# Feed-forward attention: the second turned P is copied ahead of the v bias, the logits go behind the second q, and the norms' four small operations read constant columns

## The chip, the core and the metric

The kernel runs on 1 core of one Trainium2 chip. The metric is the device time of one execution in microseconds. Before the change three runs gave a median of 2551.06 us (2548.21 to 2552.83).

## What is computed

Three sublayers follow one another on x, 8 x 1024 tokens of 256 channels: half a feed-forward block, a causal attention, and the same half feed-forward block again. The change lies in the feed-forward block, which holds an attention of its own over groups of 16 tokens, two layer norms and a routed mixture of 8 experts:

```python
def _mha(x, w, b, ow, ob):            # 4 heads, over 16 tokens at a time
    qkv = x @ w.T + b
    ...
    scores = jnp.einsum('nhld,nhmd->nhlm', q, k) / np.float32(np.sqrt(HD))
    attn = jax.nn.softmax(scores, axis=-1)
    o = jnp.einsum('nhlm,nhmd->nhld', attn, v).transpose(2, 0, 1, 3).reshape(L, N, D)
    return o @ ow.T + ob
y1 = _ln(x + _mha(x, in_proj_w, in_proj_b, out_proj_w, out_proj_b), ln1_g, ln1_b)
y2 = _ln(y1 + _moe(y1, wg, w1, b1, w2, b2), ln2_g, ln2_b)
...
x = x + 0.5 * _L0_ffn_ref(_layernorm(x, axis=-1), ...)
x = x + _L0_attn_ref(_layernorm(x, axis=-1), ...)
x = x + 0.5 * _L0_ffn_ref(_layernorm(x, axis=-1), ...)
```

## The kernel before

The order of the work is written out by hand for each engine, and semaphores tie the engines together. `ffn_attention` runs twice, in the first and the last stage of the kernel. Each time it goes over NG = 16 groups of 4 x 128 tokens, and each engine has a `body(n, u)` for group n; u is n modulo 2 and picks one of two buffers. The bodies are software pipelined: while group n is in its softmax and output, the q and k of group n + 1 are projected and group n + 2 is loaded and normalised.

What each engine does in a body, as far as the change and the prediction's steps touch it:

- **TensorE** (`tensor`): `project_qk(n+1, i)` (L420, four of them, all into one PSUM bank), `transpose_p(n, t)` (L457, four token tiles, all into one bank), `weigh_v(n, t)` (L467), `project_v` (L432) and `project_out` (L482), which share two PSUM banks, `scores` (L447), `transpose_x` (L403). `weigh_v(n, 1)` waits for the copied turned P of tile 1 (`s_pTsb`) and for the copied output of tile 0 (`s_osb`). `project_v(n+1, 0)` writes the banks that `y_out(n, 0)` reads, so it waits for that (`s_res`).
- **VectorE** (`vector`): `y_out` (L704, L706) adds the output projection to the residual and to the logits' second part, `y_stats` (L646 to L656) and `x_stats` (L631 to L641) make the two norms' mean and variance, `pT_out(n, t)` (L683) copies the turned P out of PSUM, `v_out` (L696) adds the v bias, `q_out` (L689) the q bias, `own_scores` (L662 to L668) and `normalise` (L673 to L677) are the softmax, `logits_out` (L713) scales the 8 router logits of each of the group before's 4 token tiles, four operations of 128x8.
- **ScalarE** (`scalar`): the norms' scaling (L541, L550), copies out of PSUM (`o_out`, L582), the scores' seed (L557), which waits for `own_scores`.
- **GpSimd** (`gpsimd`), in this order in each body: `spread(n, 2)` (L836), `y_rstd` (L801, L803), `x_ahead(n+2)` (L826), `spread(n, 3)` (L836), `x_rstd` (L792, L794), `x_bias(n+1)` (L819), `y_scale` (L807), `y_shift` (L812), `spread(n+1, 0)` and `spread(n+1, 1)`. L826, L819, L807 and L812 are passes over 128x1024 elements that read and write SBUF.

The end of the two statistics on VectorE reads (the y one is the same with its own names, L655 and L656):

```python
nc.vector.tensor_scalar(xnm[:, :], xmv[:, :, 0], -1.0, None, ALU.mult)                       # L640
nc.vector.tensor_scalar(xve[:, :], xmv[:, :, 1], EPS, None, ALU.add).then_inc(s_xve, 1)      # L641
```

All small buffers of the stage are pieces of one large SBUF tile (`wide`), so the profile shows them under one name, ffn_xs.

Of the kernel before, what the change touches and what calls it, by code (L numbers as in the profile page):

```python
# [17 lines left out]
ALU = mybir.AluOpType  # L18
# [3 lines left out]
P = 128  # L22
B, T, C = 8, 1024, 256
# [3 lines left out]
GT = 4  # L27
GW = GT * P
NG = TILES // GT
EPS = 1e-5  # L30
FH = 4
FD = C // FH
NE = 8
# [101 lines left out]
def prepare(core, d, relrow):  # L135
    nc = core.nc
# [13 lines left out]
    core.ffn_qk_b = core.keep("ffn_qk_b", [P, 4])  # L150
    core.attn_qk_b = core.keep("attn_qk_b", [P, 4])
    core.mhalf = core.keep("mhalf", [P, GT])
    core.gate_row = core.keep("gate_row", [P, NE])
    core.own = core.keep("own", [P, 16])
    core.b1T = core.keep("b1T", [P, NE * FB])
# [2 lines left out]
    with Phase(core, "const") as ph:  # L158
# [12 lines left out]
        s_pool, s_dve, s_ident, s_tps, s_tsb, s_linesb = (  # L171
            ph.sem(x) for x in ("pool", "dve", "ident", "tps", "tsb", "linesb"))
# [12 lines left out]
        @block.sync  # L185
        def _(sp):
            with nc.allow_non_contiguous_dma("small transposed loads"):
                sp.dma_start(embT[:, :], d["L0_attn_rel_emb"].rearrange("b h -> h b")).then_inc(s_emb, 16)
                sp.dma_start(core.ffn_qk_b[:, :], d["L0_ffn_in_proj_b"][0:2 * C].rearrange("(j p) -> p j", p=P)).then_inc(s_rows, 16)
                sp.dma_start(core.attn_qk_b[:, :], d["L0_attn_b_attn"][0:2 * C].rearrange("(j p) -> p j", p=P)).then_inc(s_rows, 16)  # L190
            for k, (name, at, n) in enumerate((("L0_ffn_in_proj_w", 0, 6), ("L0_ffn_out_proj_w", 6, 2),
                                               ("L0_attn_W_attn", 8, 6), ("L0_attn_W_proj", 14, 2))):
                sp.dma_start(wraw[:, at:at + n, :], d[name].rearrange("(m p) c -> p m c", p=P)).then_inc(s_w[k], 16)
            sp.dma_start(b1raw[:, :], d["L0_ffn_b1"].rearrange("e (k p) -> (e k) p", p=P)).then_inc(s_b1, 16)
            sp.wait_ge(s_linesb, 2)
            sp.dma_start(relrow, line[:, :, :]).then_inc(s_line, 16)
            sp.wait_ge(s_line, 16)
            sp.wait_ge(s_rows, 16 * 11)

        @block.gpsimd  # L200
        def _(pool):
            nc.gpsimd.memset(core.ident[:, :], 0.0).then_inc(s_pool, 1)
            nc.gpsimd.memset(core.ones[:, :], 1.0).then_inc(s_pool, 1)
            pool.wait_ge(s_pool, 2)
            nc.gpsimd.affine_select(out=core.ident[:, :], in_=core.ident[:, :], compare_op=ALU.not_equal, fill=1.0,
                                    base=0, pattern=[[-1, P]], channel_multiplier=1).then_inc(s_ident, 1)
            nc.gpsimd.affine_select(out=core.before[:, :], in_=core.ones[:, :], compare_op=ALU.is_gt, fill=0.0,
                                    base=0, pattern=[[1, P]], channel_multiplier=-1).then_inc(s_pool, 1)
            nc.gpsimd.iota(col[:, :], pattern=[[1, P]], base=P, channel_multiplier=-1).then_inc(s_ident, 1)

            nc.gpsimd.memset(core.mhalf[:, :], -0.5).then_inc(s_pool, 1)

        @block.vector
        def _(dve):
# [70 lines left out]
def ffn_attention(core, ph, lend, x, rows, logits, first, tables, early_loads):  # L285


    nc = core.nc
    xg = x.rearrange("(p t) c -> p (t c)", p=P)
    rowsg = rows.rearrange("(p t) c -> p t c", p=P)  # L290
    wide, kv, xs, ys, back = lend
    CN = C + NE
# [3 lines left out]
    prob = wide.take(2, FH, P)  # L296
    oT = wide.take(KB, GW)
    res = wide.take(GT, C)
    lg = wide.take(GT, NE)
    probT = wide.take(FH * P)  # L300
    wback = wide.take(KB, C)
    cols = wide.take(6)
# [4 lines left out]
    xst, xmv, xve, xrs, xnm, xnb = (wide.take(GT, 6), wide.take(GT, 2), wide.take(GT), wide.take(GT), wide.take(GT),  # L307
                                    wide.take(GT))
    yst, ymv, yve, yrs, ynm, ynb = (wide.take(GT, 6), wide.take(GT, 2), wide.take(GT), wide.take(GT), wide.take(GT),
                                    wide.take(GT))  # L310
# [20 lines left out]
    pairv = core.ps[:, VA:VA + 2, :]  # L331
# [295 lines left out]
    def vector(dve):  # L627
        def x_stats(n, u):
            dve.wait_ge(s_load[u], (n - u) * 8 + 16)
            for t in range(GT):  # L630
                ins = nc.vector.bn_stats(xst[:, t, :], xin[:, u, t, :])  # L631
            ins.then_inc(s_xst, 1)
            wait_apart(dve, s_xst, n + 1)
            if not under(n, 1):
                dve.wait_ge(s_xnb, n)
            for t in range(GT):
                ins = nc.vector.bn_aggr(xmv[:, t, :], xst[:, t, :])
            ins.then_inc(s_xmv, 1)
            dve.wait_ge(s_xmv, n + 1)
            nc.vector.tensor_scalar(xnm[:, :], xmv[:, :, 0], -1.0, None, ALU.mult)  # L640
            nc.vector.tensor_scalar(xve[:, :], xmv[:, :, 1], EPS, None, ALU.add).then_inc(s_xve, 1)  # L641

        def y_stats(n):
            dve.wait_ge(s_res, 2 * n + 2)
            for t in range(GT):
                ins = nc.vector.bn_stats(yst[:, t, :], res[:, t, :])  # L646
            ins.then_inc(s_yst, 1)
            wait_apart(dve, s_yst, n + 1)
            if not under(n, 1):
                dve.wait_ge(s_ynb, n)  # L650
            for t in range(GT):
                ins = nc.vector.bn_aggr(ymv[:, t, :], yst[:, t, :])
            ins.then_inc(s_ymv, 1)
            dve.wait_ge(s_ymv, n + 1)
            nc.vector.tensor_scalar(ynm[:, :], ymv[:, :, 0], -1.0, None, ALU.mult)  # L655
            nc.vector.tensor_scalar(yve[:, :], ymv[:, :, 1], EPS, None, ALU.add).then_inc(s_yve, 1)  # L656

        def own_scores(q):
            dve.wait_ge(s_sps, q + 1)
# [19 lines left out]
        def pT_out(n, t):  # L679
            dve.wait_ge(s_pTps, 4 * n + t + 1)  # L680
            if not (under(n, 1) and t < 1):
                dve.wait_ge(s_ops, 4 * n + t)
            nc.vector.tensor_copy(probT[:, :], bank[PT]).then_inc(s_pTsb, 1)  # L683

        def q_out(n, u, j):
            dve.wait_ge(s_qkps, 4 * n + QK_ORDER.index(j) + 1)
            if not under(n, 2):
                dve.wait_ge(s_sps, 2 * n - 2)
            nc.vector.tensor_scalar(qT[:, u, j, :], bank[QK], core.ffn_qk_b[:, j:j + 1], FD ** -0.5,  # L689
                                    ALU.add, ALU.mult).then_inc(s_qsb, 1)  # L690

        def v_out(n, u, h):
            dve.wait_ge(s_vps, 2 * n + h + 1)
            if not under(n, 2):
                dve.wait_ge(s_ops, 4 * n - 4)
            nc.vector.tensor_tensor(vv[:, u, 2 * h:2 * h + 2, :], pairv[:, :, 0:CN],  # L696
                                    over(core.rows["ffn_v"][:, :], 2, 1), ALU.add).then_inc(s_vsb, 1)

        def y_out(n, u, h):
            dve.wait_ge(s_yps, 2 * n + h + 1)  # L700
            dve.wait_ge(s_xres, n + 1)
            if not under(n, 1):
                dve.wait_ge(s_yn, n)
            nc.vector.tensor_tensor(res[:, 2 * h:2 * h + 2, :], pairv[:, :, 0:C],  # L704
                                    xres[:, u, 2 * h:2 * h + 2, :], ALU.add)
            nc.vector.tensor_tensor(lg[:, 2 * h:2 * h + 2, :], pairv[:, :, C:CN],  # L706
                                    vv[:, u, 2 * h:2 * h + 2, C:CN], ALU.add).then_inc(s_res, 1)

        def logits_out(n):
            dve.wait_ge(s_yrs, n + 1)  # L710
            dve.wait_ge(s_res, 2 * n + 2)
            for t in range(GT):
                ins = nc.vector.scalar_tensor_tensor(  # L713
                    out=logits[:, bass.ds(n * GT + t, 1), :].rearrange("p t e -> p (t e)"),
                    in0=lg[:, t, :], scalar=yrs[:, t:t + 1], in1=core.gate_row[:, :],
                    op0=ALU.mult, op1=ALU.add)
            ins.then_inc(s_lgsb, 1)

# [36 lines left out]
        def body(n, u):  # L755
            prev, nxt, nxt2 = exist(n)
            if prev:
                y_out(n - 1, 1 - u, 1)
            normalise(2 * n + 1)
            if prev:  # L760
                y_stats(n - 1)
            pT_out(n, 0)
            if nxt2:
                x_stats(n + 2, u)
            v_out(n, u, 1)
            if prev:
                logits_out(n - 1)
            pT_out(n, 1)
            if nxt:
                q_out(n + 1, 1 - u, 0)  # L770
            pT_out(n, 2)
            if nxt:
                q_out(n + 1, 1 - u, 1)
            y_out(n, u, 0)
            pT_out(n, 3)
            if nxt:
                own_scores(2 * n + 2)
                v_out(n + 1, 1 - u, 0)
                normalise(2 * n + 2)
                own_scores(2 * n + 3)  # L780
        each(NG, body)
        y_out(NG - 1, (NG - 1) % 2, 1)
        y_stats(NG - 1)
        logits_out(NG - 1)


    def gpsimd(pool):
# [1640 lines left out]
```

## Time and profile before

| | |
|---|---|
| median of 3 runs | 2551.06 us (2548.21 to 2552.83) |
| profiled execution, its own time | 2549.55 us |
| its span, first to last instruction | 2547.8 us |
| TensorE / VectorE / ScalarE / GpSimd busy | 2206.7 / 1952.8 / 1519.8 / 961.5 us |
| mean granted TensorE clock | 0.946 of full speed |
| groups of the feed-forward attention in the span | about 62 to 407 us and 1965 to 2331 us |

Busy time is an average over stages with different limits, and the change touches only the two stretches of the last line. There a group comes every 22.89 us, so its stretch is read from the timeline of one group in the middle. A row of the timeline is start, duration, engine, line, operation, tiles and shapes; in square brackets stands the idle time of the engine just before it and what ended that. PE is TensorE, DVE VectorE, ACT ScalarE, POOL GpSimd. Operations of one line in succession are merged into one row (x4).

### The profile page before, as it was taken

Reading aid. Unit: us, or ns where it says so; the run is one execution under the profiler, and the core shown is the slowest. Engines: PE = TensorE matmul, PEld = TensorE weight load, DVE = VectorE, ACT = ScalarE, POOL = GpSimd, SP = SyncE. Lnnn points to the kernel's source line nnn. Section 1 sums busy time; section 2 is a strip of 40 time slices with the busy share of each in tenths; the row PEclk is TensorE's granted clock in tenths of the full one; section 3 lists DMA queues with packets and bytes.
Section 4 is the critical chain, followed back from the end, with each engine's and each line's share of the span. In section 5 each row is a group of like instructions: output and inputs, shape, how many; then the busy total and the mean of one; then the engine's idle time right before and its main releaser. Section 6 shows DMA issues by size and latency. Waiting matters only on the chain. (4 is left out here: it accounts for less than half of the span.)

```text
span 2547.8 us, 44413 instructions
## 1 busy us (share of the span) xinstructions
PE 2206.7 (87%) x15218; PEld 1317.5 (52%) x15220; DVE 1952.8 (77%) x5108; ACT 1519.8 (60%) x3101; POOL 961.5 (38%) x1045
## 2 busy tenths in 40 slices
PE   6999997986499689999999999999997999994770
PEld 4666665875255334444444444444374666663650
DVE  4777776679599688898989898889665777777692
ACT  2444442456244359999999999999922444441561
POOL 2677663377344500000000000000022677663576
PEclk7999998999699879999999999999998999997895
DMA  3332251572255645554445555555163222121452
GB/s 105 99 105 79 72 183 58 214 249 91 101 176 169 159 92 104 105 105 100 96 100 105 105 102 100 96 103 106 27 194 113 67 75 67 59 83 58 133 171 93
DMA packets 244671, 281.43 MB, mean 110 GB/s; under 512 B 41808, under 2 KB 212880, under 8 KB 243808
## 3 DMA queue, kind: packets, MB, share of 16 engines
q1 hardware_dynamic: 217712, 218.02, 34.5%
q0 software_dynamic: 16384, 50.35, 6.1%
q10 hardware_dynamic: 10352, 10.23, 1.4%
q8 instruction: 122, 2.00, 0.4%
q14 instruction: 101, 0.83, 0.1%
HBM read 190.63 MB, written 94.16 MB: 112 GB/s over the span
## 5 line engine op out<-in xcount | busy, mean ns | idle before, releaser
L2160 DVE CUSTOM_DVE_ANT_0 banks<-banks,attn_bias 128x128 f32<-128x128 f32 (+7 forms) x1024 | 760.0, 779 | 108.1 <-PE banks L1867 82.7
L2073 ACT ACTIVATE attn_probT<-banks 128x512 f32<-128x512 f32 x1152 | 622.6, 622 | 61.1 <-PE banks L1884 50.8
L1867 PE MATMUL banks<-attn_kst,attn_qst 96*128 96x512 bf16 (+3 forms) x1536 | 421.2, 336 | 22.5 <-DMA attn_qst<-qparts 12.5
L1884 PE MATMUL banks<-attn_qst,attn_kst 99*128 99x256 bf16 (+3 forms) x2176 | 411.1, 281 | 15.6 <-ACT attn_probT L2073 7.3
L2218 POOL CAST attn_lowp<-attn_lowT 128x32 bf16<-128x32 f32 x64 | 13.4, 209 | 849.9 <-DVE attn_lowT L2168 849.9
L1906 PE MATMUL banks<-attn_probT,attn_vb 128*32 128x256 f32 (+3 forms) x4352 | 315.5, 400 | 7.8 <-ACT attn_probT L2073 7.2
L1884 PEld LDWEIGHTS banks<-attn_qst,attn_kst 99*128 99x128 bf16 x2176 | 187.2, 97 | 170.0 <-ACT attn_probT L2073 55.3
L420 PE MATMUL banks<-ffn_xT,winT 128*128 128x512 f32 x512 | 246.3, 604 | 4.6 <-DVE ffn_w L689 1.7
L1867 PEld LDWEIGHTS banks<-attn_kst,attn_qst 96*128 96x128 bf16 x1536 | 117.3, 97 | 255.5 <-DVE attn_low L2160 158.0
L2061 ACT COPY banks<-attn_biasT 128x512 f32<-128x512 f32 x384 | 228.0, 629 | 28.1 <-DMA attn_biasT<-neardT 21.4
L836 POOL TENSOR_TENSOR ffn_xs<-ffn_xs,own 128x512 f32<-128x512 f32 x128 | 134.4, 1060 | 250.5 <-DVE ffn_xs L677 145.4
L1906 PEld LDWEIGHTS banks<-attn_probT,attn_vb 128*32 128x32 f32 x4352 | 106.1, 109 | 132.7 <-ACT attn_probT L2073 70.0
L1047 POOL DMA_INDIRECT ffn_xs<-rows,ffn_inv x128 | 124.2, 970 | 132.4 <-DVE ffn_inv L1383 87.0
L1278 PE MATMUL banks<-ffn_w,ffn_xT 128*128 128x256 f32 x512 | 121.9, 393 | 44.4 <-ACT banks L1111 44.4
L2160 DVE DVE_READ_ACCUMULATOR2_ANT attn_low<- 128x1 f32 x1024 | 145.3, 142 | 0.0
L575 ACT ACTIVATE ffn_w<-banks,ffn_qk_b 128x512 f32<-128x512 f32 x64 | 44.0, 687 | 156.9 <-PE banks L420 156.9
L420 PEld LDWEIGHTS banks<-ffn_xT,winT 128*128 128x128 f32 x512 | 93.4, 193 | 75.8 <-issue 63.1
L1278 PEld LDWEIGHTS banks<-ffn_w,ffn_xT 128*128 128x128 f32 x512 | 97.8, 196 | 62.6 <-ACT ffn_xT L1105 49.7
L432 PE MATMUL banks<-winT,ffn_xT 128*128 128x264 f32 x512 | 128.6, 394 | 1.0 <-DVE ffn_xs L706 1.0
L482 PE MATMUL banks<-woutT,ffn_xs 128*128 128x264 f32 x512 | 128.4, 395 | 0.9 <-ACT ffn_xs L582 0.9
L582 ACT COPY ffn_xs<-banks 128x256 f32<-128x256 f32 x128 | 47.0, 367 | 133.5 <-PE banks L467 130.5
L683 DVE COPY ffn_xs<-banks 128x512 f32<-128x512 f32 x128 | 87.8, 686 | 42.6 <-PE banks L457 42.1
(252 smaller groups left out, 4062.3 us busy)
## 6 DMA issues: line engine op xcount, KB each, us to landing
rows<-ffn_xs SPq DMA_DIRECT2D x64, 512.0 KB, 4.6
attn_qst<-qparts SPq DMA_DIRECT2D x384, 64.0 KB, 3.0
attn_kst<-kparts SPq DMA_DIRECT2D x186, 128.0 KB, 5.3
ffn_xs<-in_L_ffn_w_dram SPq DMA_DIRECT2D x16, 1024.0 KB, 12.2
attn_biasT<-neardT SPq DMA_DIRECT2D x128, 128.0 KB, 5.5
attn_bias<-neard SPq DMA_DIRECT2D x128, 128.0 KB, 2.2
qparts<-qkv_part SPq DMA_DIRECT2D x32, 384.0 KB, 2.8
kparts<-qkv_part SPq DMA_DIRECT2D x32, 384.0 KB, 2.8
```

The costliest lines, as they stand in the source:

```text
L420: mm = nc.tensor.matmul(bank[QK], core.winT[:, k, j * P:(j + 1) * P], xT[:, u, k, :], start=(k == 0), stop=(k == KB - 1))
L432: mm = nc.tensor.matmul(bank[VA + t % 2][:, 0:CN], xT[:, u, k, t * P:(t + 1) * P], core.winT[:, k, 2 * C:3 * C + NE], start=(k == 0), stop ...
L482: mm = nc.tensor.matmul(bank[VA + t % 2][:, 0:CN], oT[:, k, t * P:(t + 1) * P], core.woutT[:, k, :], start=(k == 0), stop=(k == KB - 1))
L836: nc.gpsimd.tensor_tensor(prob[:, t % 2, :, :].rearrange("p (b j) (l i) -> p b (j l) i", b=2, i=16), over(mine, 16, 3), wide_own, ALU.mult ...
L1047: pool.indirect_dma_start(xs[:, n, t, :], None, rows, bass.IndirectOffsetOnAxis(ap=inv[:, i:i + 1], axis=0)).then_inc(s_got[n % 2], 16)
L1278: mm = nc.tensor.matmul(part, xT[:, u, k, t * P:(t + 1) * P], w12[:, k, expert(n, u)], start=False, stop=(k == KB - 1), skip_group_check=True)
L1867: mm = nc.tensor.matmul(score[k % 2][:, a:e], qst[0:K6, u, half, hh, ii * P:(ii + 1) * P], kst[0:K6, u, hh, a:e], start=True, stop=True)
L1884: mm = nc.tensor.matmul(tbank[t % 3][:, at:at + nb * P], kst[:, u, hh, j * P:(j + 1) * P], qst[:, u, half, hh, x:x + nb * P], start=(k == ...
L1906: mm = nc.tensor.matmul(obank[32 * hh:32 * hh + 32, x:x + nb * P], vb[:, u, j, hh, :], probT[:, g % 2, i, at:at + nb * P], start=hh not in ...
L2061: nc.scalar.copy(tbank[t % 3].rearrange("p (a c) -> p a c", a=2), over(near[:, 0:2 * P], 2, 1)).then_inc(s_seed, 1)
L2073: nc.scalar.activation(probT[:, g % 2, i, 0:w], tbank[t % 3][:, 0:w], ACT.Exp, scale=-1.0).then_inc(s_exp, 1)
L2160: nc.vector.tensor_tensor_reduce(out=part, in0=part, in1=bias[:, hh, T - w:T], scale=1.0, scalar=BIG, op0=ALU.add, op1=ALU.min, accum_out= ...
```

## The change

In the VectorE body, `pT_out(n, 1)` moves ahead of `v_out(n, u, 1)`, and `logits_out(n - 1)` moves from behind `v_out(n, u, 1)` to behind the second `q_out` and ahead of `y_out(n, u, 0)`. The logits' first half `lg` gets two buffers. The four `tensor_scalar` operations of the norms (L640, L641, L655, L656) become `tensor_tensor` operations whose second input is a column of constants in SBUF, filled once by GpSimd at the start.

```diff
+    core.minus = core.keep("minus", [P, GT])
+    core.eps = core.keep("eps", [P, GT])
...
+            nc.gpsimd.memset(core.minus[:, :], -1.0).then_inc(s_pool, 1)
+            nc.gpsimd.memset(core.eps[:, :], EPS).then_inc(s_pool, 1)
...
-    lg = wide.take(GT, NE)
+    lg = wide.take(2, GT, NE)
...
-            nc.vector.tensor_scalar(xnm[:, :], xmv[:, :, 0], -1.0, None, ALU.mult)
-            nc.vector.tensor_scalar(xve[:, :], xmv[:, :, 1], EPS, None, ALU.add).then_inc(s_xve, 1)
+            nc.vector.tensor_tensor(xnm[:, :], xmv[:, :, 0], core.minus[:, :], ALU.mult)
+            nc.vector.tensor_tensor(xve[:, :], xmv[:, :, 1], core.eps[:, :], ALU.add).then_inc(s_xve, 1)
...
-            nc.vector.tensor_scalar(ynm[:, :], ymv[:, :, 0], -1.0, None, ALU.mult)
-            nc.vector.tensor_scalar(yve[:, :], ymv[:, :, 1], EPS, None, ALU.add).then_inc(s_yve, 1)
+            nc.vector.tensor_tensor(ynm[:, :], ymv[:, :, 0], core.minus[:, :], ALU.mult)
+            nc.vector.tensor_tensor(yve[:, :], ymv[:, :, 1], core.eps[:, :], ALU.add).then_inc(s_yve, 1)
...
             if nxt2:
                 x_stats(n + 2, u)
+            pT_out(n, 1)
             v_out(n, u, 1)
-            if prev:
-                logits_out(n - 1)
-            pT_out(n, 1)
             if nxt:
                 q_out(n + 1, 1 - u, 0)
             pT_out(n, 2)
             if nxt:
                 q_out(n + 1, 1 - u, 1)
+            if prev:
+                logits_out(n - 1, 1 - u)
             y_out(n, u, 0)
             pT_out(n, 3)
```

VectorE's order in one group, before, from the end of `x_stats` to `y_out(n, 0)`. L637 to L641 are `x_stats`, L696 `v_out`, L713 `logits_out`, L683 `pT_out` of tiles 1 and 2, L689 `q_out`, L704 `y_out`:

```order
L637 BN_AGGR ffn_xs<-ffn_xs 128x2 x4
L640 TENSOR_SCALAR ffn_xs<-ffn_xs 128x4
L641 TENSOR_SCALAR ffn_xs<-ffn_xs 128x4
L696 TENSOR_TENSOR ffn_xs<-banks,row_ffn_v 128x528
L713 SCALAR_TENSOR_TENSOR ffn_logits<-ffn_xs,gate_row 128x8 x4
L683 COPY ffn_xs<-banks 128x512
L689 TENSOR_SCALAR ffn_w<-banks,ffn_qk_b 128x512
L683 COPY ffn_xs<-banks 128x512
L689 TENSOR_SCALAR ffn_w<-banks,ffn_qk_b 128x512
L704 TENSOR_TENSOR ffn_xs<-banks,ffn_xs 128x512
```

In it the logits and the v bias stand ahead of tile 1's copy. The same stretch of VectorE's order after the change, where the lines are numbered 4 higher:

```order
L641 BN_AGGR ffn_xs<-ffn_xs 128x2 x4
L644 TENSOR_TENSOR ffn_xs<-ffn_xs,minus 128x4
L645 TENSOR_TENSOR ffn_xs<-ffn_xs,eps 128x4
L687 COPY ffn_xs<-banks 128x512
L700 TENSOR_TENSOR ffn_xs<-banks,row_ffn_v 128x528
L693 TENSOR_SCALAR ffn_w<-banks,ffn_qk_b 128x512
L687 COPY ffn_xs<-banks 128x512
L693 TENSOR_SCALAR ffn_w<-banks,ffn_qk_b 128x512
L717 SCALAR_TENSOR_TENSOR ffn_logits<-ffn_xs,gate_row 128x8 x4
L708 TENSOR_TENSOR ffn_xs<-banks,ffn_xs 128x512
```

Tile 1's copy now follows the statistics at once, the four logits operations have come down past one `q_out`, a copy and a second `q_out` to stand directly ahead of `y_out`, and the two small operations have a second SBUF input. The order of the other engines is the same but for GpSimd's two memsets at the start.

## Rows read from the trace of the kernel before

**Rows 1.** The page, busy time, share of the span and instructions of each engine.

```profile
PE 2206.7 (87%) x15218; PEld 1317.5 (52%) x15220; DVE 1952.8 (77%) x5108; ACT 1519.8 (60%) x3101; POOL 961.5 (38%) x1045
```

**Rows 2.** Busy time by window, one group: TensorE, loads, VectorE, ScalarE, GpSimd, granted clock, DMA.

```profile
2102.33:2125.22 22.89, 22.17 (x137) 14.80 (x137) 17.14 (x48) 10.26 (x21) 15.87 (x12) 1.00 0.24 70
```

**Rows 3.** The chain that ended last, same group: start, duration, what.

```profile
2110.18 0.76 DVE ffn_logits L713 x4
...
2118.61 1.98 PE banks L432 x8
```

**Rows 4.** Timeline of the same group, all engines, from x_ahead to the scores' seed.

```profile
2107.11 2.36 POOL L826 TENSOR_TENSOR ffn_xs<-ffn_xs,row_ln_b 128x1024 f32<-128x1024 f32 x1
...
2108.14 1.36 DVE L640 TENSOR_SCALAR ffn_xs<-ffn_xs 128x4 f32<-128x4 f32 x1
...
2108.99 1.88 PE L420 MATMUL banks<-ffn_xT,winT 128*128 128x512 f32 x4
2109.41 0.16 DVE L641 TENSOR_SCALAR ffn_xs<-ffn_xs 128x4 f32<-128x4 f32 x1
...
2109.43 1.06 POOL L836 TENSOR_TENSOR ffn_xs<-ffn_xs,own 128x512 f32<-128x512 f32 x1
...
2110.10 0.84 DVE L713 SCALAR_TENSOR_TENSOR ffn_logits<-ffn_xs,gate_row 128x8 f32<-128x8 f32 x4
...
2110.57 0.35 ACT L582 COPY ffn_xs<-banks 128x256 f32<-128x256 f32 x1
2110.86 0.68 DVE L683 COPY ffn_xs<-banks 128x512 f32<-128x512 f32 x1
...
2111.60 0.66 PE L467 MATMUL banks<-ffn_xs 128*64 128x128 f32 x8 [0.72 <-DVE ffn_xs L683]
...
2114.03 2.35 POOL L807 TENSOR_TENSOR ffn_xs<-ffn_xs,row_ln_g 128x1024 f32<-128x1024 f32 x1
...
2114.60 0.75 DVE L689 TENSOR_SCALAR ffn_w<-banks,ffn_qk_b 128x512 f32<-128x512 f32 x1 [1.03 <-PE banks L420]
...
2116.38 0.69 DVE L704 TENSOR_TENSOR ffn_xs<-banks,ffn_xs 128x512 f32<-128x512 f32 x1 [1.03 <-PE banks L482]
2116.47 2.36 POOL L812 TENSOR_TENSOR ffn_xs<-ffn_xs,row_ln_b 128x1024 f32<-128x1024 f32 x1
...
2116.99 0.16 DVE L706 TENSOR_TENSOR ffn_xs<-banks,ffn_xs 128x16 f32<-128x16 f32 x1
...
2118.54 2.05 PE L432 MATMUL banks<-winT,ffn_xT 128*128 128x264 f32 x8
2118.66 1.23 DVE L662 TENSOR_REDUCE ffn_xs<-banks 128x64 f32<-128x1024 f32 x1 [0.41 <-PE banks L447]
...
2119.91 1.02 ACT L557 CAST banks<-mask 128x1024 f32<-128x1024 bf16 x1 [2.57 <-DVE ffn_xs L662]
```

**Rows 5.** VectorE's timeline at 2110.0 to 2110.2, the first logits operation by itself.

```profile
2110.10 0.41 DVE L713 SCALAR_TENSOR_TENSOR ffn_logits<-ffn_xs,gate_row 128x8 f32<-128x8 f32 x1
```

**Rows 6.** Line L467 on TensorE, whole span: idle before it until, us, times.

```profile
  DVE ffn_xs L683: 22.9, 30
```

**Rows 7.** By line, whole span: count, duration ns min/median/max, first and last start.

```profile
L713 DVE SCALAR_TENSOR_TENSOR ffn_logits<-ffn_xs,gate_row x128: 213/218/416, 87.9 to 2328.6; 128x8 f32<-128x8 f32 x128
...
L1612 DVE TENSOR_TENSOR qkv_f<-qkv_f,qkv_part x64: 678/692/1643, 678.5 to 866.2; 128x512 f32<-128x512 f32 x64
```

**Rows 8.** Timeline at 744.1 us, outside the feed-forward: a two-input operation meets a GpSimd pass.

```profile
743.72 1.16 POOL L1665 TENSOR_TENSOR qkv_part<-qkv_f,qkv_part 128x512 bf16<-128x512 f32 x1 [0.98 <-ACT qkv_part L1564]
744.10 1.32 DVE L1612 TENSOR_TENSOR qkv_f<-qkv_f,qkv_part 128x512 f32<-128x512 f32 x1
```

**Rows 9.** Timeline at 2311.4 us, last group: a logits operation and a short GpSimd operation.

```profile
2311.41 0.26 DVE L713 SCALAR_TENSOR_TENSOR ffn_logits<-ffn_xs,gate_row 128x8 f32<-128x8 f32 x1
2311.45 0.20 POOL L803 TENSOR_TENSOR ffn_xs<-ffn_xs 128x4 f32<-128x4 f32 x1
```

**Rows 10.** The last group but one: GpSimd's y_shift in the timeline.

```profile
2298.21 2.35 POOL L812 TENSOR_TENSOR ffn_xs<-ffn_xs,row_ln_b 128x1024 f32<-128x1024 f32 x1
```

More of the change, by code:

```diff
@@ L705, in y_out, with logits_out @@
                                     xres[:, u, 2 * h:2 * h + 2, :], ALU.add)
-            nc.vector.tensor_tensor(lg[:, 2 * h:2 * h + 2, :], pairv[:, :, C:CN],
+            nc.vector.tensor_tensor(lg[:, u, 2 * h:2 * h + 2, :], pairv[:, :, C:CN],
                                     vv[:, u, 2 * h:2 * h + 2, C:CN], ALU.add).then_inc(s_res, 1)
-        def logits_out(n):
+        def logits_out(n, u):
             dve.wait_ge(s_yrs, n + 1)
@@ L714, in logits_out @@
                     out=logits[:, bass.ds(n * GT + t, 1), :].rearrange("p t e -> p (t e)"),
-                    in0=lg[:, t, :], scalar=yrs[:, t:t + 1], in1=core.gate_row[:, :],
+                    in0=lg[:, u, t, :], scalar=yrs[:, t:t + 1], in1=core.gate_row[:, :],
                     op0=ALU.mult, op1=ALU.add)
@@ L783, in vector @@
         y_stats(NG - 1)
-        logits_out(NG - 1)
+        logits_out(NG - 1, (NG - 1) % 2)
     def gpsimd(pool):
```

## The prediction
> **What bounds the kernel now.** I read the page first: TensorE is busy 87% of the span [rows 1], but that mixes stages, so I took one group in the middle of the second feed-forward attention. In the window of that group TensorE is busy 22.17 of 22.89 us at full granted clock [rows 2]: it is the bound, with 0.72 us open. The timeline shows where: `weigh_v(n, 1)` (L467) starts after 0.72 us of idle time that VectorE's copy L683 ended [rows 4]. The chain of waits runs over VectorE just there, through the four logits operations [rows 3]. The whole-span row of L467 has 30 such waits, 22.9 us [rows 6]; 26 of them are the groups 1 to 13 of the two calls, the other four lie in the last two groups, which load or project nothing further.
>
> Why is VectorE late? L640, an operation on 128x4 elements, takes 1.36 us. It starts at 2108.14 and ends at 2109.50; GpSimd's pass `x_ahead` (L826) runs from 2107.11 to 2109.47 [rows 4]. The first logits operation tells the same: 0.41 us instead of a median of 0.218, from 2110.10 to 2110.51, while GpSimd's L836 ends at 2110.49 [rows 4, 5, 7]. So some VectorE operations stand still until a GpSimd pass over SBUF ends. Which ones, decides this case.
>
> **Constant columns: nothing.** L640 is a `tensor_scalar` with one SBUF input; the change makes it a `tensor_tensor` with two. Does that escape? The nearest row of that form is L1612, an operation on two SBUF inputs: median 0.692 us, but 1.32 us where it starts at 744.10 inside GpSimd's L1665, which ends at 744.88; it ends 0.54 us later, about as if it had only begun then [rows 7, 8]. The logits operations have two SBUF inputs as well, and wait. So I take the new L640 to wait as the old one did. The Trainium skill, "SBUF — State Buffer", section "Who interferes with whom", says that `tensor_tensor` has no mode that takes both ports, but that with both inputs in SBUF it contends with GpSimd's reads, and that the one that issues second fully blocks. By that rule the columns buy nothing; the trace agrees (1.32 against 0.69 us). Were L640 free, 1.2 us would come off VectorE's way to L683, and TensorE would still not start before the time worked out below, which others set: worth nothing either way. The two y operations stand where GpSimd is about to wait for them; I take them at their old price. The memsets fill eight columns once at the start, beside loads: nothing.
>
> **The copy moved forward: up to 0.62 us a group.** With `pT_out(n, 1)` right behind L641 (end 2109.57) it ends near 2110.25. TensorE is done with L420 at 2110.87, and ScalarE's copy of tile 0's output, for which L467 waits too, at 2110.92 [rows 4]. With the 0.06 us from L683's end (2110.86 + 0.68) to L467's start (2111.60), L467 can start at 2110.98: 0.62 us earlier. `v_out` and the first `q_out` move behind the copy; their readers come over a microsecond later. 26 groups give 16 us, if TensorE keeps the lead to the end of the group.
>
> **The logits moved down: into the longest GpSimd stretch.** They now follow the second `q_out` (L689), which before ended at 2115.35 and with TensorE 0.62 us earlier ends near 2114.7. GpSimd's `y_scale` (L807) runs from 2114.03 to 2116.38 and `y_shift` (L812) from 2116.47 to 2118.83 [rows 4]. GpSimd's queue is busy without a break from `x_ahead` on and hangs on the y statistics, so the change does not move it. The first logits operation therefore stands still for 1.7 us, to 2116.38. Then 0.09 us are open before L812 starts. After their first release the four took 0.45 us before (2110.49 to 2110.94), so about 0.14 us each, the first at once. The second, done about 0.17 us after the release, should get through. The third starts about 0.10 us after the release, 0.01 to 0.02 us behind L812's start. Is that too late? In the last group a logits operation that started 0.04 us *ahead* of the short L803 still ended only with it (2311.67 against 2311.65; 0.26 instead of 0.218 us) [rows 7, 9]. So a start behind L812 loses by some 0.06 us: the third waits for all of L812, to 2118.83. This price has a bound from either side: nothing (it slips through) and the whole pass, 2.36 us; the row of L803 is the nearest, and it says the whole.
>
> **What is then late.** Behind the logits in VectorE's queue stands `y_out(n, 0)`, and TensorE's `project_v(n+1, 0)` (L432) waits for it, because they share the PSUM banks. Two logits operations after 2118.83 end at 2119.00. L704 starts about 0.08 us before such an end (as L683 did, 2110.86 against 2110.94), and from its start to L706's end are 0.77 us (2116.38 to 2117.15): 2119.69. With 0.06 us L432 starts at 2119.75, where it started at 2118.61 before [rows 3, 4]: **1.14 us later**, and the 0.62 us of the copy are spent in the wait. Does more become late behind that? `pT_out(n, 3)`, 0.68 us, and L662, 1.23 us, end near 2121.5, and the seed L557, 1.02 us, near 2122.6 [rows 4]; TensorE comes to the second scores, past L432 (1.98 us) and two blocks of 0.6 us, near 2122.9. So no second stall. GpSimd's next `spread` has as much slack as before, since it waits on the same shifted chain.
>
> **The sum.** 26 groups x 1.14 us = 29.6 us. In group 14 there is no `x_ahead`, and `y_shift` ends at 2300.56 [rows 10]; by the same steps L432 starts about 0.3 us late, twice: 0.6 us. Groups 0 and 15: nothing. Together +30.2 us: 2549.55 becomes 2579.8 for the profiled execution. Its own time lies 1.5 us under the median of 2551.06, so I forecast **2581 us**, slower by 1.2%. The size has two doubts. L432 takes 1.98 us where other rows of eight such products take about 0.2 us less, and may be that much shorter after a wait: 26 x 0.2 = 5 us off. And L641, now with two inputs, may be caught by `spread(n, 3)` (L836, 2109.43 to 2110.49), which it passes today; then `x_rstd` starts some 0.25 us later and everything behind it on GpSimd too: 26 x 0.25 = 6.5 us more, 2587. The forecast's own range is 2572 to 2592.
>
> **Rivals.**
> - *The logits slip through* (chance 0.18, faster). `y_shift` does not catch the third and fourth operation: they end at 2116.38 + 0.45, `y_out` near 2117.5, and L432, ready near 2118.0, never waits. Then the copy's gain stays: 26 x 0.62 = 16 us, **2535 us**. For it: L641 starts 0.02 us ahead of L836 today and is not held [rows 4], so a GpSimd pass does not take hold at its very start. Against it: the row of L803, and that the third starts behind L812. The point from which it decides is the third operation's start: 0.06 us or more earlier and the case turns over.
> - *A mixture* (0.04, no change). The meeting differs from group to group. About 9 stopped groups pay for 17 that gain (9 x 1.14 against 17 x 0.62), which is 2551 us. Against it: in the rows of before the groups repeat, 22.89 us each.
> - *The second small operation is caught as well* (0.25 of the 0.78 for slower), with 2587 us as worked out above. For it: two inputs where there was one. Against it: its start stays ahead of L836's.
>
> **How the numbers follow.** A measurement of this kernel tells about 0.2%, 5 us, from no change. Slower by more: 0.78 (0.53 as summed, 0.25 with the second operation caught). Within: 0.04. Faster: 0.18. The own range of the forecast holds about 0.75; to hold 8 in 10 the range reaches down over the mixture: 2546 to 2592. The faster case lies outside it.
>
> **What would show each step.** In the profile of the changed kernel: the new L640 still over 1.3 us and ending with `x_ahead`; L467 without idle time of 0.72 us before it; the first logits operation about 1.8 us long, the third about 2.3 us, ending with `y_shift`; `y_out` starting near the end of `y_shift`; TensorE idle some 1.8 us ahead of L432, released by `y_out`'s L706; a group of about 24.0 us instead of 22.89. The prediction is wrong if the logits operations show only one long duration, or if a group comes in less than 22.89 us.

## The result and the profile after

The changed kernel takes 2586.21 us (median of 6 runs, 2584.3 to 2590.54) against 2551.76 us for the kernel before (6 runs, 2548.21 to 2556.01): a ratio of 1.0136, 95% interval 1.0123 to 1.0149. It is slower by 31 to 38 us, 2581 us having been forecast. The profiled execution took 2579.85 us, its span 2578.1 us.

Busy time by window of one group in the middle of the second feed-forward attention (columns as in [rows 2]):

```profile
2097.33:2121.43 24.10, 22.21 (x137) 14.82 (x137) 20.37 (x48) 10.14 (x21) 15.83 (x12) 1.00 0.22 66
```

A group takes 24.10 us where it took 22.89 [rows 2]. TensorE's busy time is the same, 22.21 against 22.17 us at full granted clock; VectorE's has grown from 17.14 to 20.37 us with the same 48 operations. Nothing was added to its work, so some of its operations are longer because they stand still.

Timeline of that group after the change (it answers to [rows 4]; lines are 4 higher):

```profile
2102.11 2.36 POOL L830 TENSOR_TENSOR ffn_xs<-ffn_xs,row_ln_b 128x1024 f32<-128x1024 f32 x1
...
2103.14 1.35 DVE L644 TENSOR_TENSOR ffn_xs<-ffn_xs,minus 128x4 f32<-128x4 f32 x1
...
2103.99 1.88 PE L424 MATMUL banks<-ffn_xT,winT 128*128 128x512 f32 x4
2104.41 0.15 DVE L645 TENSOR_TENSOR ffn_xs<-ffn_xs,eps 128x4 f32<-128x4 f32 x1
2104.42 1.06 POOL L840 TENSOR_TENSOR ffn_xs<-ffn_xs,own 128x512 f32<-128x512 f32 x1
2104.48 0.68 DVE L687 COPY ffn_xs<-banks 128x512 f32<-128x512 f32 x1
...
2105.57 0.35 ACT L586 COPY ffn_xs<-banks 128x256 f32<-128x256 f32 x1
...
2106.06 0.66 PE L471 MATMUL banks<-ffn_xs 128*64 128x128 f32 x8 [0.19 <-ACT ffn_xs L586]
...
2109.01 2.35 POOL L811 TENSOR_TENSOR ffn_xs<-ffn_xs,row_ln_g 128x1024 f32<-128x1024 f32 x1
...
2109.73 4.21 DVE L717 SCALAR_TENSOR_TENSOR ffn_logits<-ffn_xs,gate_row 128x8 f32<-128x8 f32 x4
...
2111.44 2.34 POOL L816 TENSOR_TENSOR ffn_xs<-ffn_xs,row_ln_b 128x1024 f32<-128x1024 f32 x1
...
2113.87 0.68 DVE L708 TENSOR_TENSOR ffn_xs<-banks,ffn_xs 128x512 f32<-128x512 f32 x1
2114.47 0.16 DVE L710 TENSOR_TENSOR ffn_xs<-banks,ffn_xs 128x16 f32<-128x16 f32 x1
...
2114.77 2.02 PE L436 MATMUL banks<-winT,ffn_xT 128*128 128x264 f32 x8 [1.70 <-DVE ffn_xs L710]
```

Read from the top, it tells the case. The first small operation, now with a column of constants (L644), still takes 1.35 us and ends with `x_ahead` (L830: 2102.11 + 2.36 = 2104.47). The copy L687 follows at once, and TensorE's `weigh_v` (L471) has 0.19 us of idle time left, ended by ScalarE, where it had 0.72, ended by VectorE. So far the change gives most of what was forecast for the copy. Then the four logits operations take 4.21 us instead of 0.84. `y_out` (L708) comes behind them, and TensorE stands idle for 1.70 us ahead of `project_v` (L436), where it had not waited.

VectorE's timeline at 2109.80, 2111.60 and 2112.0 to 2113.0 takes the four apart:

```profile
2109.73 1.65 DVE L717 SCALAR_TENSOR_TENSOR ffn_logits<-ffn_xs,gate_row 128x8 f32<-128x8 f32 x1
...
2111.44 2.37 DVE L717 SCALAR_TENSOR_TENSOR ffn_logits<-ffn_xs,gate_row 128x8 f32<-128x8 f32 x1
```

The first takes 1.65 us and ends 0.02 us behind `y_scale` (L811, to 2111.36). The second is not in the list, since it took its ordinary 0.21 us. The third starts at 2111.44, with `y_shift` (L816), and ends 0.03 us behind it (2113.81 against 2113.78). The fourth is ordinary again.

### The profile page after: what moved, and what is told of

Same layout as the page of the kernel before. It is cut to its first block and busy times, and to the rows that moved or that the text cites. A ratio compares the mean times of both kernels' runs of the same rounds, so it can differ in the third digit from the quotient of the medians.

```text
span 2578.1 us, 44415 instructions
## 1 busy us (share of the span) xinstructions
PE 2203.1 (85%) x15218; PEld 1315.4 (51%) x15220; DVE 2043.8 (79%) x5108; ACT 1515.7 (59%) x3101; POOL 960.7 (37%) x1047
## 5 line engine op out<-in xcount | busy, mean ns | idle before, releaser
L1888 PE MATMUL banks<-attn_qst,attn_kst 99*128 99x256 bf16 (+3 forms) x2176 | 411.0, 281 | 15.6 <-ACT attn_probT L2077 7.3
L424 PE MATMUL banks<-ffn_xT,winT 128*128 128x512 f32 x512 | 244.5, 600 | 4.6 <-DVE ffn_w L693 1.7
L840 POOL TENSOR_TENSOR ffn_xs<-ffn_xs,own 128x512 f32<-128x512 f32 x128 | 134.4, 1060 | 283.2 <-DVE ffn_xs L681 185.4
L436 PE MATMUL banks<-winT,ffn_xT 128*128 128x264 f32 x512 | 128.4, 394 | 46.2 <-DVE ffn_xs L710 46.2
L561 ACT CAST banks<-mask 128x1024 f32<-128x1024 bf16 x62 | 63.0, 1017 | 141.7 <-DVE ffn_xs L666 139.0
L424 PEld LDWEIGHTS banks<-ffn_xT,winT 128*128 128x128 f32 x512 | 92.9, 192 | 75.2 <-issue 62.3
L436 PEld LDWEIGHTS banks<-winT,ffn_xT 128*128 128x128 f32 x512 | 93.3, 192 | 65.7 <-issue 52.6
```

The lines of the kernel that those rows point to most:

```text
L424: mm = nc.tensor.matmul(bank[QK], core.winT[:, k, j * P:(j + 1) * P], xT[:, u, k, :], start=(k == 0), stop=(k == KB - 1))
L436: mm = nc.tensor.matmul(bank[VA + t % 2][:, 0:CN], xT[:, u, k, t * P:(t + 1) * P], core.winT[:, k, 2 * C:3 * C + NE], start=(k == 0), stop ...
L840: nc.gpsimd.tensor_tensor(prob[:, t % 2, :, :].rearrange("p (b j) (l i) -> p b (j l) i", b=2, i=16), over(mine, 16, 3), wide_own, ALU.mult ...
L1888: mm = nc.tensor.matmul(tbank[t % 3][:, at:at + nb * P], kst[:, u, hh, j * P:(j + 1) * P], qst[:, u, half, hh, x:x + nb * P], start=(k == ...
```

## The experiments

Each was timed in five rounds beside the kernel before on the same chip; ratios are against that, with 95% intervals. Theory A is the prediction's: two-input logits operations are stopped by `y_scale`, and the third of them by `y_shift` as well.

**The copy alone.** The logits go back behind the v bias; copy and columns stay.

```diff
             pT_out(n, 1)
             v_out(n, u, 1)
+            if prev:
+                logits_out(n - 1, 1 - u)
...
-            if prev:
-                logits_out(n - 1, 1 - u)
             y_out(n, u, 0)
```

> The logits stand right behind the v bias again; tile 1's copy stays ahead of both and the constant columns stay. Theory A (two stops: the logits meet y_scale, and the third of them meets y_shift as well): faster than before by 26 x 0.53 us = 14 us, near 2538 us, because the wait of 1.70 us ahead of project_v is gone and the copy's gain is left (the wait ahead of weigh_v falls from 0.72 to 0.19 us, as in the changed kernel). Rival B (the columns cost the time: two-input operations that are stopped): as slow as the changed kernel, near 2585 us, or between.

Ratio 1.0001 (0.9992 to 1.0010), median 2553.6 us: a miss for the time, though not for the groups 1 to 13. There a group takes 22.35 us; the chain of waits has its first `project_qk` at 2105.14 and the next at 2127.49. Group 14 takes the gain back. Its stretch, VectorE's timeline, GpSimd's and TensorE's:

```profile
2292.09 6.99 DVE L717 SCALAR_TENSOR_TENSOR ffn_logits<-ffn_xs,gate_row 128x8 f32<-128x8 f32 x4
2299.00 0.74 DVE L693 TENSOR_SCALAR ffn_w<-banks,ffn_qk_b 128x512 f32<-128x512 f32 x1
...
2292.00 2.35 POOL L823 TENSOR_TENSOR ffn_xs<-ffn_xs,row_ffn_out 128x1024 f32<-128x1024 f32 x1
2294.30 2.34 POOL L811 TENSOR_TENSOR ffn_xs<-ffn_xs,row_ln_g 128x1024 f32<-128x1024 f32 x1
2296.72 2.34 POOL L816 TENSOR_TENSOR ffn_xs<-ffn_xs,row_ln_b 128x1024 f32<-128x1024 f32 x1
...
2292.74 0.66 PE L471 MATMUL banks<-ffn_xs 128*64 128x128 f32 x8 [0.19 <-ACT ffn_xs L586]
...
2299.80 3.63 PE L424 MATMUL banks<-ffn_xT,winT 128*128 128x512 f32 x4 [5.81 <-DVE ffn_w L693]
```

In group 14 no new group is loaded, so GpSimd has no `x_ahead` and `x_rstd` and starts its three long passes earlier: 2292.00, just ahead of the logits. They meet all three passes and take 6.99 us. `q_out` (L693) comes behind them, and TensorE waits 5.81 us for it. From this group's `weigh_v(n, 1)` (2292.74) to the first `weigh_v` of group 15 (2317.20) are 24.46 us; in the kernel before the same two are 16.73 us apart (2294.19 to 2310.92). The first call loses as much: 7.9 us. Together that is 15.6 us, a little more than the 26 x 0.53 = 13.8 us that the others gain, and the kernel's time is unchanged within its interval. The expectation had checked the new place against groups 1 to 13 alone. The rule of the theory stands, and is seen a third time; rival B does not explain 22.35 us a group.

**The columns alone.**

```diff
-            nc.vector.tensor_scalar(xnm[:, :], xmv[:, :, 0], -1.0, None, ALU.mult)
+            nc.vector.tensor_tensor(xnm[:, :], xmv[:, :, 0], core.minus[:, :], ALU.mult)
...
```

> The kernel before with the constant columns alone, order unchanged. Theory A: no change, 2551 us within 3 us; the first x operation still takes about 1.34 us and ends with x_ahead. Rival B: slower, by up to 30 us. Rival C (a two-input operation escapes the GpSimd pass): L640's successor takes under 0.2 us.

Ratio 0.9999 (0.9990 to 1.0008). The row of the first x operation, duration ns min/median/max:

```profile
L644 DVE TENSOR_TENSOR ffn_xs<-ffn_xs,minus x32: 164/1341/1801, 27.4 to 2270.4; 128x4 f32<-128x4 f32 x32
```

Before, the median of L640 was 1360 ns. A second SBUF input is no way around the GpSimd pass, and costs nothing either. Rivals B and C fall.

**The order alone**, with the `tensor_scalar` operations of before:

```diff
-            nc.vector.tensor_tensor(xnm[:, :], xmv[:, :, 0], core.minus[:, :], ALU.mult)
+            nc.vector.tensor_scalar(xnm[:, :], xmv[:, :, 0], -1.0, None, ALU.mult)
...
```

> The changed order with the four tensor_scalar operations of before. Theory A: the changed kernel's time, 2586 us within 4 us; the x operation takes 1.36 us instead of 1.34. Rival B (the columns carry part of the loss): at least 8 us faster than the changed kernel.

Ratio 1.0141 (1.0125 to 1.0157), median 2589.5 us: the changed kernel's loss, all of it without the columns.

**Two of the four, and three of the four.** These move part of the logits behind the next group's first `own_scores`, where GpSimd waits for VectorE. The diff is that with two; the other has 3 for 2:

```diff
             if prev:
-                logits_out(n - 1, 1 - u)
+                logits_out(n - 1, 1 - u, range(2))
             y_out(n, u, 0)
             pT_out(n, 3)
             if nxt:
                 own_scores(2 * n + 2)
+            if prev:
+                logits_out(n - 1, 1 - u, range(2, GT))
+            if nxt:
                 v_out(n + 1, 1 - u, 0)
```

> The changed kernel, but only the logits operations of tiles 0 and 1 stand ahead of y_out; those of tiles 2 and 3 come behind the first own_scores of the next group. Theory A: the first is stopped until y_scale ends (1.65 us), the second slips through the 0.08 us ahead of y_shift, none is stopped by y_shift; y_out is done before TensorE asks for it: near 2538 us, faster than before by 14 us. Rival D (it is the stop by y_scale, or the place ahead of y_out as such, that costs the time): still slower than before, by most of 34 us.

> As the run with two, but three of the four stand ahead of y_out and one behind own_scores. Theory A: the third is stopped by the whole of y_shift (2.36 us); as slow as the changed kernel less one operation of 0.14 us in each of 26 groups: about 4 us under it, near 2581 us. Rival D: between the run with two and the changed kernel, in proportion.

With two: 0.9931 (0.9917 to 0.9944), median 2535.84 us. With three: 1.0104 (1.0089 to 1.0120), 2580.21 us. One operation of 0.21 us makes 44 us. Timeline of one group with two ahead of `y_out` (its lines are 8 above those of before on GpSimd):

```profile
2106.66 2.35 POOL L815 TENSOR_TENSOR ffn_xs<-ffn_xs,row_ln_g 128x1024 f32<-128x1024 f32 x1
2107.39 1.78 DVE L717 SCALAR_TENSOR_TENSOR ffn_logits<-ffn_xs,gate_row 128x8 f32<-128x8 f32 x2
2109.09 2.35 POOL L820 TENSOR_TENSOR ffn_xs<-ffn_xs,row_ln_b 128x1024 f32<-128x1024 f32 x1
2109.10 0.68 DVE L708 TENSOR_TENSOR ffn_xs<-banks,ffn_xs 128x512 f32<-128x512 f32 x1
2110.66 2.05 PE L436 MATMUL banks<-winT,ffn_xT 128*128 128x264 f32 x8
```

The pair still waits for `y_scale` (1.78 us), but slips through before `y_shift` takes hold. `y_out` starts at 2109.10 and L436 has no idle time. So the wait for `y_scale` is free, and the meeting with `y_shift` is the loss: rival D falls.

**Half a shift.** `y_shift` on 128 of 256 channels.

```diff
-            nc.gpsimd.tensor_tensor(y1[:, u, :, :], y1[:, u, :, :], over(core.rows["ln1_b"][:, :], GT, 1),
-                                    ALU.add).then_inc(s_y1, 1)
+            nc.gpsimd.tensor_tensor(y1[:, u, :, 0:C // 2], y1[:, u, :, 0:C // 2],
+                                    over(core.rows["ln1_b"][:, 0:C // 2], GT, 1), ALU.add).then_inc(s_y1, 1)
```

> The changed kernel, but y_shift adds its bias to 128 of the 256 channels only (the other half is left out), so the pass takes some 1.2 us instead of 2.36. Theory A: the third logits operation is stopped for some 1.2 us, the wait ahead of project_v falls from 1.70 to 0.5 us, 26 x 1.2 = 31 us less than the changed kernel: near 2555 us. Rival D (the loss does not hang on y_shift): as slow as the changed kernel.

Ratio 0.9998 (0.9989 to 1.0006), median 2551.97 us, 34 us under the changed kernel. The pass takes 1.27 us (first row below: ns min/median/max), and the third logits operation of a group in the middle 1.29 us (second row, VectorE's timeline). TensorE's idle time ahead of L436 that `y_out` ended is 17.8 us in 28 waits, against 46.2 us in 30 in the changed kernel.

```profile
L816 POOL TENSOR_TENSOR ffn_xs<-ffn_xs,row_ln_b x32: 1266/1268/1602, 93.1 to 2335.7; 128x512 f32<-128x512 f32 x32
...
2118.28 1.29 DVE L717 SCALAR_TENSOR_TENSOR ffn_logits<-ffn_xs,gate_row 128x8 f32<-128x8 f32 x1
```

**One SBUF input in the same place.**

```diff
-                ins = nc.vector.scalar_tensor_tensor(
-                    out=logits[:, bass.ds(n * GT + t, 1), :].rearrange("p t e -> p (t e)"),
-                    in0=lg[:, u, t, :], scalar=yrs[:, t:t + 1], in1=core.gate_row[:, :],
-                    op0=ALU.mult, op1=ALU.add)
+                ins = nc.vector.tensor_reduce(
+                    logits[:, bass.ds(n * GT + t, 1), :].rearrange("p t e -> p (t e)"),
+                    lg[:, u, t, :].rearrange("p (e o) -> p e o", o=1), AX.X, ALU.max)
```

> The changed kernel with the four logits operations in the same place, but as reductions over one element, 128x8, with one SBUF input: the scaling and the gate row are left out. Theory A (it is the second SBUF input that is stopped): no logits operation takes over 0.25 us, no wait ahead of project_v, near 2536 us. Rival G (any operation of VectorE on SBUF is stopped in that place): as slow as the changed kernel.

Ratio 0.9935 (0.9923 to 0.9948), median 2535.72 us. All 128 operations are ordinary, the longest 161 ns, in the place where their two-input form takes up to 2372 ns:

```profile
L717 DVE TENSOR_REDUCE ffn_logits<-ffn_xs x128: 148/151/161, 92.6 to 2313.2; 128x8 f32<-128x8 f32 x128
...
2104.69 2.35 POOL L810 TENSOR_TENSOR ffn_xs<-ffn_xs,row_ln_g 128x1024 f32<-128x1024 f32 x1
2105.41 0.36 DVE L717 TENSOR_REDUCE ffn_logits<-ffn_xs 128x8 f32<-128x8 f32 x4
```

The second and third line show them in one group: they start 0.72 us behind the start of `y_scale` and end while it runs. It is the form of the operation that is stopped, not the place. Rival G falls. That the second SBUF input is what makes the form is not shown: the reduction is another operation as well, and it leaves out the scaling by a column. In the kernel before L640, with one SBUF input, was stopped as long as its two-input successor (1.36 against 1.35 us).

**All four behind `own_scores`** (the diff with two, with no logits ahead of `y_out`).

> All four logits operations come behind the first own_scores of the next group, where GpSimd waits for VectorE; copy and columns as in the changed kernel. Theory A: no logits operation is stopped in any group, 0.22 us each; a group takes 22.36 us; as fast as the run with two of four, near 2536 us. Rival F (ahead of the v bias they make the softmax and GpSimd's spread late): slower than that run by up to 26 x 0.45 = 12 us.

Ratio 0.9934 (0.9920 to 0.9949), median 2537.95 us: as with two of four. No logits operation is over 0.26 us. Rival F would have cost 12 us and does not show.

**And ScalarE's copy ahead of the y norm.** On top of that run:

```diff
+            o_out(n, 0)
             if prev:
                 y_norm(n - 1, 1 - u)
-            o_out(n, 0)
```

> The run with the logits late, and on ScalarE the copy of tile 0's output stands ahead of the y norm's scaling. Theory: the last wait ahead of weigh_v(n, 1), 0.19 us in each of 26 groups, is ScalarE's: it goes, and 5 us with it, near 2532 us. Rival: the y norm is some 0.4 us later and y_scale with it, or another wait takes its place: as the run with the logits late, 2537 us.

Ratio 0.9889 (0.9872 to 0.9906), median 2524.02 us: 14 us under the run with all four behind `own_scores`, where 5 us were expected. The direction was right, the size short. A group takes 22.09 us against 22.36: beside the wait of 0.19 us, TensorE's busy time falls from 22.17 to 22.09 us, which makes 26 x 0.27 = 7.0 us. And group 15 had a wait of 1.99 us on ScalarE's copy, which falls to 0.78 us on VectorE's, in each call. Behind the longer wait the granted clock fell: in the second call the eight output products took 3.19 us at a mean of 0.61, here 2.05 us at 1.00. From its first `weigh_v` to its last, group 15 takes 7.36 us in either call instead of 9.99 and 9.88, 5.2 us together. That makes 12 of the 14 us; the rest is within the spread of the runs. Busy time by window over one group:

```profile
2097.38:2119.47 22.09, 22.09 (x138) 14.79 (x140) 16.93 (x48) 10.30 (x20) 15.83 (x13) 1.00 0.24 72
```

TensorE is busy in all of it. This version beats both kernels: 28 us under the one before, 62 us under the changed one.

## Why the prediction came out

- **Constant columns, nothing:** shown both ways, alone (0.9999) and taken out (1.0141 against the changed kernel's 1.0136). The Trainium skill, "SBUF — State Buffer", section "Who interferes with whom", says that a VectorE instruction with two SBUF inputs contends with a GpSimd instruction that reads SBUF. The trace agrees for both forms: 1.35 us for the 128x4 elements of L644, which takes 0.16 us where it is not stopped, and 2.37 us instead of 0.22 for the 128x8 of L717. As the one-input L640 waited as long, the change of inputs neither helped nor hurt.
- **The copy, up to 0.62 us a group:** 0.53 us, a wait of 0.72 that became 0.19. The rest of the wait is ScalarE's, as worked out, but 0.19 instead of 0.11 us: ScalarE's copy ends 0.05 us behind L424 (2105.92 against 2105.87), as in the rows, and L471 starts 0.14 us after it (2106.06), where the prediction had taken the 0.06 us of VectorE's copy. The three runs without a loss behind it (two of four, one input, all four behind `own_scores`) are 15 to 17 us faster than the kernel before; 26 x 0.53 is 13.8 us.
- **The third operation stopped for the whole pass:** shown by the timeline (2.37 us) and by three experiments: two instead of three, half the pass, one input. With half the pass the wait ahead of L436 is 0.63 us in the group in the middle, where 0.5 was expected. The row of L803, a GpSimd operation of 0.20 us, was enough to say on which side the meeting falls.
- **1.14 us a group:** measured 1.21. Counted from `x_ahead`, L432 (now L436) starts where it was put: 12.66 us behind its start, where 12.64 was forecast. It does not get shorter after the wait (2.02 us); the doubt of 5 us downwards did not come about.
- **The second small operation caught by `spread`:** no. L645 starts 0.01 us ahead of it and takes its ordinary 0.15 us. This rival had 0.25 and was not what happened.
- **Group 14, 0.3 us:** a wait of 0.32 us in each call; from its `weigh_v(n, 1)` to that of group 15 it takes 0.50 us longer than before (20.47 against 19.97). So 26 x 1.21 + 2 x 0.50 = 32.5 us.
- **What the sum left out:** the granted clock. Behind the wait of 1.69 us in group 13 of the first call it fell to a mean of 0.55, L436 took 3.49 us, and the group 25.73 us, 1.6 us more than the others. From the first `weigh_v` of a call to its last, the two profiles differ by 18.0 us in the first call (367.57 against 349.56) and 16.9 in the second (366.72 against 349.79), 34.9 us together, which fits the 34.5 us between the medians. That the two profiled executions differ by 30.3 us only comes from ahead of the first call's first `weigh_v`: it starts at 59.38 us after and at 63.60 before. So the 2581 us forecast lie 5 us under the measured median: 1.8 us are the 0.07 us a group, 1.6 us that one group, and the rest lies in the first and the last groups. The stop of the third logits operation and the wait ahead of L436, on which the sum stands, came as forecast; what missed were sizes and the clock.
- **What the prediction's method missed** came up in the first experiment: a place was judged by the repeating groups alone. In the changed kernel group 14 cost little, so the forecast did not suffer. One row was read loosely: the four other waits of [rows 6] all lie in group 15 (1.11 us at 2310.92 and 0.78 us at 2320.94 in the second call), not in the last two groups; no term hung on it.

## What to carry to other kernels

Before an operation of VectorE is moved, look at its form and at what GpSimd does at the new time: a 0.2 us operation with two SBUF inputs can become as long as the pass it meets, and a series of them meets each pass that starts between two of them. Put such operations where GpSimd is waiting for VectorE, and check the first and last rounds of a loop apart from the repeating ones. A wait that ends on VectorE may have ScalarE just behind it: here the first gave 0.7% and the second 0.5% when they were taken away in turn.

## What the runs showed of the hardware

- How small a lead over a GpSimd pass is enough depended on the operation. Of the logits operations, one that starts 0.13 us ahead of `y_shift` gets through (2111.31, the start of the second and third in VectorE's timeline), and one that starts with it waits to its end (L717 at 2111.44, L816 at 2111.44). So does one that starts 0.01 us ahead of the pass: in group 14 of the run with the copy alone the second starts at 2294.29, L811 at 2294.30, and it takes 2.37 us. In the last groups one with a lead of 0.04 us over L803 waited as well [rows 9]. The 128x4 operation L645 with a lead of 0.01 us over L840 (2104.41 against 2104.42) takes its ordinary 0.15 us. So the form of the operation matters, and these runs do not say how.
- Reductions, and operations that read PSUM and one SBUF tile, ran at their usual length beside the same passes (L717 as a reduction 0.15 us beside `y_scale`; L708 0.68 us beside `y_shift` in the run with two of four).
- In the run with the copy alone, TensorE was idle for 5.81 us in group 14. In the stretch behind that its mean granted clock was 0.54 of full speed, near the lower of its two levels, 1.2 GHz, and the four products took 3.63 us, where four of the same line took 1.88 us at 2290.67, before the idle time:

```profile
2299.80:2303.43 3.63, 3.63 (x5) 1.67 (x6) 0.54 (x1) 0.00 (x0) 0.00 (x0) 0.54 0.42 144
```

Of the 26 waits ahead of L436 in groups 1 to 13 of the changed kernel, 25 left L436 at 2.02 us, in the group in the middle at a granted clock of 1.00. Behind the wait of group 13 in the first call the granted clock fell to a mean of 0.55 (TensorE's timeline, and busy time by window):

```profile
382.83 3.49 PE L436 MATMUL banks<-winT,ffn_xT 128*128 128x264 f32 x8 [1.69 <-DVE ffn_xs L710]
...
382.83:386.32 3.49, 3.49 (x10) 2.27 (x12) 2.03 (x4) 1.20 (x2) 0.00 (x0) 0.55 0.44 150
```
